# Writing out the loops of a graph-network kernel: the attention's loops on four engines, and TensorE's loop in each adjacency pass

**Profiler page.** The page is one execution under the profiler, slowest core; times in us unless marked ns, Lnnn a source line. Parts: engine busy times, 40 slices in busy tenths (PEclk is TensorE's granted clock), DMA queues, the critical chain, the costliest instruction groups (busy, mean ns, idle before and its releaser), DMA issues.

```text
span 1770.8 us, 26215 instructions
## 1 busy us (share of the span) xinstructions
PE 1666.0 (94%) x8529; PEld 1391.4 (79%) x8529; DVE 1440.4 (81%) x1537; ACT 1243.5 (70%) x1220; POOL 402.4 (23%) x589
## 2 busy tenths in 40 slices
PE   7999999999998999869999999999979999799995
PEld 6888788888887888748888988899868886378884
DVE  7888888888888888888877777778788886888886
ACT  6677677677776777668777777777656776376666
POOL 1111121111111211233323333333012110023420
PEclk9999999999999999969999999999989999999998
DMA  9999699879996988733333333333368985049983
GB/s 396 387 386 383 242 349 338 336 273 343 338 338 223 345 337 338 294 143 108 136 139 139 128 118 139 143 142 142 153 257 331 344 339 205 1 171 332 332 332 113
DMA packets 60372, 444.26 MB, mean 251 GB/s; under 512 B 6368, under 2 KB 10624, under 8 KB 10752
## 3 DMA queue, kind: packets, MB, share of 16 engines
q1 hardware_dynamic: 60288, 443.36, 66.5%
HBM read 441.23 MB, written 2.11 MB: 250 GB/s over the span
## 4 chain that ended last, share of the span: by engine, by line
PE 81%; DVE 10%; ACT 4%; issue 3%; DMA 2%; DVEq 0%; POOL 0%; SPq 0%; ACTq 0%; POOLq 0%
PE ps L1014 18%; PE ps L1007 18%; PE ps L1009 18%; PE ps L1083 5%; PE ps L1098 3%; PE ps L1100 3%; PE ps L1099 3%; PE ps L1067 3%; PE ps L1069 3%; PE ps L1068 3%; DVE aL L686 2%; ACT aH L432 2%; DVE ptL L854 2%; DMA raw<-adjT 1%; DVE xrow L782 1%
## 5 line engine op out<-in xcount | busy, mean ns | idle before, releaser
L686 DVE TENSOR_TENSOR aL<-raw,aH 128x2048 fp32r<-128x2048 f32 x336 | 776.3, 2315 | 139.9 <-ACT aH L432 139.1
L432 ACT ACTIVATE aH<-raw 128x2048 fp32r<-128x2048 f32 x336 | 645.8, 1922 | 269.0 <-PE ps L1009 236.2
L1007 PE MATMUL ps<-aH,wH 128*128 128x512 f32 x1536 | 414.4, 392 | 13.2 <-ACT aH L432 10.4
L1014 PE MATMUL ps<-aL,wH 128*128 128x512 f32 x1536 | 413.3, 391 | 4.2 <-DVE aL L686 3.5
L1009 PE MATMUL ps<-aH,wL 128*128 128x512 f32 x1536 | 412.8, 391 | 0.0
L348 POOL CAST wH<-yH 128x128 fp32r (+1 forms) x192 | 146.3, 762 | 988.1 <-PE ps L1014 809.9
L1007 PEld LDWEIGHTS ps<-aH,wH 128*128 128x128 f32 x1536 | 289.1, 189 | 74.4 <-POOL wL L349 10.4
L1014 PEld LDWEIGHTS ps<-aL,wH 128*128 128x128 f32 x1536 | 287.8, 188 | 69.6 <-DVE aL L686 10.4
L1009 PEld LDWEIGHTS ps<-aH,wL 128*128 128x128 f32 x1536 | 289.9, 189 | 60.8
L854 DVE TENSOR_TENSOR ptL<-ps,ptH 128x512 fp32r<-128x512 f32 x256 | 176.6, 690 | 75.1 <-ACT ptH L505 72.5
L376 POOL TENSOR_SCALAR raw<-raw 128x2048 f32<-128x2048 f32 x64 | 122.6, 1916 | 306.9 <-ACT raw L490 306.7
(11 more groups left out here) (122 smaller groups left out, 1556.0 us busy)
## 6 DMA issues: line engine op xcount, KB each, us to landing
raw<-adjT SPq DMA_DIRECT2D x336, 1024.0 KB, 5.6
raw<-adj SPq DMA_DIRECT2D x32, 2048.0 KB, 7.8
kept<-adjT SPq DMA_DIRECT2D x16, 1024.0 KB, 7.6
xrow<-x_rows SPq DMA_DIRECT2D x2, 1024.0 KB, 7.1
xT<-norms SPq DMA_DIRECT2D x1, 2048.0 KB, 6.9
out<-xrow SPq DMA_DIRECT2D x8, 256.0 KB, 3.2
lpar<-late SPq DMA_DIRECT2D x1, 576.0 KB, 11.8
par<-early SPq DMA_DIRECT2D x1, 228.0 KB, 16.8
```

What stands on the lines that cost most here:

```text
L432: nc.scalar.activation(aH[:, h, :], src, ACT.Copy).then_inc(aH_ready, 1)
L686: dve.tensor_tensor(aL[:, h, :], src, aH[:, h, :].bitcast(F32), ALU.subtract).then_inc(aL_ready, 1)
L1007: pe.matmul(b, wH[:, r, :], aH[:, h, c], start=first and r == 0, stop=False)
L1014: ins = pe.matmul(b, wH[:, r, :], aL[:, h, c], start=False, stop=done)
```

**Old kernel.**

| what | value |
| --- | --- |
| median of three runs | 1774.99 us (1769.85 to 1777.43) |
| profiled execution, from its first to its last instruction (span) | 1770.8 us |
| TensorE busy with matmuls | 1666.0 us, 94% |
| VectorE busy | 1440.4 us, 81% |
| ScalarE busy | 1243.5 us, 70% |
| GpSimd busy | 402.4 us, 23% |
| mean granted TensorE clock | 0.975 of full speed |

**Reference program.**

```python
x = layernorm(x + gwnn(x, adj, adj, W1, f1, W2, f2))     # adj @ (f * (adj @ (x @ W))), twice: four products with adj
x = layernorm(x + attention(x, adj, beta))
x = layernorm(x + gru(relu((adj @ x) @ W_msg.T + b), x)) # fifth product with adj
x = layernorm(x + x @ W_self + (adj @ x / deg) @ W_neigh)  # sixth

def attention(x, adj, beta):
    norm2 = jnp.linalg.norm(x, axis=1, keepdims=True)
    cos = beta * (x @ x.T) / (norm2 @ norm2.T + 1e-07)
    masked = cos + (1.0 - adj) * -1000000000.0
    return jax.nn.softmax(masked, axis=1) @ x
```

**Patch.** Five `Fori` loops become Python loops. Every instruction that computes on data stays, with its order on its engine; loop branches and register computations go, waits compare with constants, and the lists get longer. TensorE's list grows from 2921 to 8345 matmuls. Nothing is changed in tiles, buffers or DMAs.

```diff
@@ gpsimd, attention
-            with pool.Fori(1, NSB) as sbi:
+            for sbi in range(1, NSB):
@@ scalar, attention
-            with act.Fori(0, (NSB - 4) // 2) as it:
+            for it in range(0, (NSB - 4) // 2):
@@ vector, attention
-            with dve.Fori(0, (NSB - 4) // 2) as it:
+            for it in range(0, (NSB - 4) // 2):
@@ tensor, multiply (all six passes)
-                with pe.Fori(1, NB // 2 - 1) as it:
+                for it in range(1, NB // 2 - 1):
@@ tensor, attention
-            with pe.Fori(1, (NSB - 4) // 2) as it:
+            for it in range(1, (NSB - 4) // 2):
```

**After the run.** The kernel now needs 1.1% less time.

The kernel after takes 1754.65 us (median of four runs, 1753.83 to 1756.61), beside 1776.21 us for the kernel before in the same measurement (1769.85 to 1778.13). The ratio is 0.989, with a 95% interval from 0.987 to 0.991: about 1.1% faster. The profiled execution has a span of 1754.7 us, 16.1 less than the one of before; the time of an execution is its span and about 1.8 us. So the profiled execution of before, whose span was taken for its time ahead of the prediction, took about 1772.6 us. The kernel before scatters over 8 to 12 us from run to run, the kernel after over 3.

The account below looks back on a forecast made before the run. TensorE was taken to bound the kernel, held up in the attention by VectorE's branch-back stalls. 1770.8 - 13.3 - 4.7 = 1752.8 us; 1756 was chosen between 1753 and 1757, range 1750 to 1762, widened to 1748 to 1767.

Parts of the forecast that it names:

- The ruler: Attention: VectorE's line 861, once a super-block; 12 intervals from super-block 1 to 13 take 380.14 us, five of them long.
- The mechanism that the chain suggested: VectorE's attention loop: code is fetched again each turn, and the 3.26 us after the branch look like that wait.
- The stalls, 13.3 us: VectorE's attention loop: five branch-back stalls go, gaining 13.3 us, with bounds of 8.5 and 16.5.
- The register instructions, 4.7 us: Attention loop: intervals fall from 30.57 to 30.18 us, gaining 4.7 us over 12, with bounds of zero and 10.9.
- TensorE's list, 0 us: Passes and attention: 46 more instruction packets on q8, 71 in all, cost 0 us, with bounds of 0 and 6.
- The rival by which TensorE starves: Passes and attention: each of 46 new packets holds up TensorE 1.1 us, giving 1808 us; chance of slower 0.04.
- ScalarE's and GpSimd's loops, 0 us: Attention: writing these loops out gains nothing, since waits for other engines cover a stall of 3 us.
- From the span to the median: Whole kernel: the sum of 1752.8 us starts from the profiled 1770.8, taken as 4.2 below the median; 1756 was chosen.
- The guess that the other runs of before had the slow clock after more of their stalls: Attention: other executions may have had it after all five stalls instead of two, worth 5.1 us.
- The signs: Profile after: no 3 us idle before line 836, intervals within 0.1 of 30.18, passes unchanged to 0.5 us, some 70 q8 packets.
- the signs of a wrong mechanism: Profile after: TensorE issue gaps in passes, longer ScalarE waits for `raw`, new VectorE idle of 1 to 3 us, or slow clock without waits.

Follow-up runs that it names:

- Pauses of 3.17 us: Kernel after plus one extra VectorE operation of 3.17 us, its result unused, at the five places where the loop branched back: 1763.7 us.
- the passes alone: Kernel before with only TensorE's loop in the six passes written out, all other loops kept: 1771.4 us, ratio 0.997.
- pauses of 3.69 us: Kernel after plus one extra VectorE operation of 3.69 us at the five places where the loop branched back: 1773.5 us.
- the first group: First of three groups of follow-up measurements; the unchanged kernel before, run beside it, had a median of 1776.8 us.

**Why the prediction was right.**

**The ruler and the cause.** Twelve intervals, five of them long because VectorE branches back: VectorE's loop alone gives everything, the other four nothing. The mechanism that the chain suggested, code fetched again in each turn, was tested from both sides: the branch kept and the body shortened (no stall at 206 and 294 instructions, none of the packets), and the branches made fewer (two stalls for two).

**The stalls, 13.3 us.** In the profiled pair this term is exactly what went, since the long intervals are gone: three of 2.0 and two of 3.7. Pauses of 3.17 us give 1.92 each, as the term needed. How many of the five stalls the slow clock follows isn't fixed: two in this profile, three with all loops but VectorE's written out, none with the passes alone. So the size of the term is that of one execution.

**The register instructions, 4.7 us.** 12 x (30.57 - 30.09) = 5.8 us. The term was 1.1 too small, because its yardstick, the interval from super-block 13 to 14 at 30.18, isn't like the others: it is 30.22 in the kernel after, where the twelve are 30.09. The cost is VectorE's alone, and 0.22 of it goes when the `If` leaves the loop (30.35), though the `If` costs nothing in written-out code. So loop and `If` cost more together than each alone; that the cost is the register instructions' is what is left over, not what a run showed.

**TensorE's list, 0 us.** 71 packets were worked out for q8, 68 came. A price of a packet doesn't show: the kernels with and without the written-out passes, 1754.65 and 1754.5 us, are the same. The rival by which TensorE starves, 1808 us, had nothing in its favour but the number of packets.

**ScalarE's and GpSimd's loops, 0 us.** Right in the number, wrong in the reason. The text took them to stall under the cover of other waits; the turns without a single instruction packet (the short loops of VectorE) show that these loops don't fetch at all, so there was no such stall to cover.

**From the span to the median.** The sum was 18.0 us less; the profiled pair gave 16.1: 1.1 more from the registers, 3.0 less from outside the stretch, which the sum didn't have. The sum's 1752.8 is a span, and the prediction read it as a time. With the 1.8 us between the two it is 1754.6, and the profiled execution of before lay 2.4 us below the median, not 4.2. The medians lie 21.6 us apart, more than the pair. So that 1756 (chosen between 1753 and 1757) comes within 1.4 of 1754.65 is in part luck: these differences offset each other. The guess that the other runs of before had the slow clock after more of their stalls is what the pauses of 3.69 us show to be possible, and the slower runs of before do have a lower mean clock: beside the first group, 0.976 to 0.980 in the seven runs up to 1773 us and 0.970 to 0.975 in the ten above. How often it fell after a stall in them isn't known. The kernel before scatters over 1769.9 to 1782.6 us and every kernel without stalls or long pauses over less than 4.5 us; but those had fewer runs, and the passes alone, with all five stalls, scattered over 3.

**The signs.** No gap of 3 us before line 836, no wait of TensorE above 1 us for `ptL`, 361 us from super-block 1 to 13, and 68 packets on q8 came as said. Two came out a little off: some intervals are 0.11 or 0.12 below 30.18, where 0.1 was allowed, and pass 1 is 0.9 us longer, where 0.5 was. None of the signs of a wrong mechanism came.

The Trainium skill (Runtime: NRT & Kernel Launch, section on instruction fetch mechanics) had the mechanism right: taken branch, target not held, stall, and written-out code fetched ahead. It gives most engines room for 512 instructions and TensorE for 2048. That TensorE's 908 fetch nothing agrees. That VectorE's loop of 338 is fetched anew doesn't, unless a part of the 512 is taken by the code fetched ahead; here the measurement decides, and VectorE's room for a loop ends between 294 and 338 instructions, for loops that lie in memory as these do.

**What to carry to other kernels.**

The branch back of a loop is free as long as its body stays where the engine holds it; its register instructions can still cost (here some 5.8 of the 19 us). Look for gaps labelled issue behind the branch of a loop's line, at the period of the loop, and for instruction packets that come in every turn: then shorten that engine's body (code that is never executed counts too), take more work in a turn, or write out that one loop, and leave the others alone. Price the stall by what the bounding engine waits for, not by its whole length: here about 1.2 us of it were covered and the rest came back whole, with the slow clock on top in some turns.

**What the runs showed of the hardware.**

- VectorE's branch back stalls for 2.84 to 3.60 us in these runs when its loop has 338, 383 or 761 instructions, and for nothing that shows with 206 or 294. A packet on q14 starts 1.0 to 1.9 us after the branch, and the stall ends about 1.8 us after that start. Each turn then has 5 packets of 8 KB on q14 (8 with 761 instructions).
- TensorE's granted clock fell from 2.4 to 1.2 GHz for 3.4 us, from about the end of the wait on, after 12 of 16 waits of 1.82 to 2.27 us in this stage, and after none of 16 waits of 1.42 to 1.77 us. It costs about 1.7 us each time (34.23 against 32.55 us before, 34.11 against 32.55 with pauses of 3.69 us), nearly as much as the wait itself.
- VectorE's loop costs TensorE 0.48 us in a super-block of 30 even where no stall falls, though VectorE is busy for only 24 of 30 us; that it is the register instructions is argued, not shown. The loops of TensorE and ScalarE, with the same kind of instructions, cost nothing.
